# A new order of linear attention, joined row sums and one joint choice of experts in a two-layer hybrid block

## The diff under test

Four things change in the tail. The second accumulator is no longer added onto the first by VectorE after the last chunk: TensorE sums both, in one accumulation. In the linear attention, ScalarE copies the last four value chunks out before it takes the exponentials of the keys, TensorE makes the last four query chunks before it transposes the keys, the transposed keys go through four banks in turn, and the context product of a chunk follows its transposes. The four bias products of a chunk become one product. The two best experts are picked for all 32 tiles at once, on the logits with the first pick masked, and the gate comes from one exponential of their difference; the first three tiles of experts and the router's products are threaded between the transposes, before the gates.

```diff
 # ScalarE
-                q_exponentials(range(HCH // 2))
+                for c in range(HCH, NCH):
+                    values1(c)
+                    if c < HCH + 2:
+                        q_exponentials([c - HCH])
 
                 act.wait_ge(s_k1x, b + 1)
                 for half in (1, 0):
                     kh = K[:, half * HALF * P:(half + 1) * HALF * P]
                     nc.scalar.activation(kh, kh, ACT.Exp, bias=SMALL[:, 8:9],
                                          accum_out=KSUM[:, half:half + 1]).then_inc(s_k1e, 1)
-                for c in range(HCH, NCH):
-                    values1(c)
-                q_exponentials(range(HCH // 2, HCH))
+                q_exponentials([2])
                 for i, c in enumerate(k_order):
                     act.wait_ge(s_kT, b * NCH + i + 1)
-                    nc.scalar.activation(KT[:, c * CH:(c + 1) * CH], BK[c], ACT.Copy).then_inc(s_kTc, 1)
-                q_exponentials(range(HCH, NCH))
+                    nc.scalar.activation(KT[:, c * CH:(c + 1) * CH], BK[1 + i % HCH], ACT.Copy).then_inc(s_kTc, 1)
+                    if 3 + i < NCH:
+                        q_exponentials([3 + i])
...
 # VectorE
-                        if c == 1 and ready is s_y0:
-                            dve.wait_ge(s_zero, b + 1)
-                            merge(b * NCH + NCH, 1, True)
...
+                dve.sem_inc(s_merge, 2)
                 onto_x_and_normed(s_y0, s_x0, 0)
...
-                q_summed(slice(0, HCH - 1))
+                q_summed(slice(0, 1))
                 q_shifted(range(HCH, NCH))
-                q_summed(slice(HCH - 1, HCH))
+                q_summed(slice(1, HCH))
...
+                def one_hot(best, onehot):
+
+                    mix_link(v.reduce_max(best, L[:, :, :], X_AX))
+                    mix_link(v.tensor_tensor(onehot, L[:, :, :], over(best), ALU.is_equal))
                     mix_link(v.tensor_tensor(onehot, onehot, rank, ALU.mult))
                     mix_link(v.reduce_max(top, onehot, X_AX))
                     mix_link(v.tensor_tensor(onehot, rank, over(top), ALU.is_equal))
...
+                def best_two():
+
+                    l = L[:, :, :]
+                    mix_link(v.tensor_tensor(l, l, RB[:, :].unsqueeze(1).to_broadcast([P, T, EXPERTS]), ALU.add))
+                    one_hot(first, OH[:, :, :])
+                    mix_link(v.scalar_tensor_tensor(l, OH[:, :, :], MASKED, l, ALU.mult, ALU.add))
+                    one_hot(other, TK[:, :, :])
+                    v.tensor_tensor(ratio, other, first, ALU.subtract).then_inc(s_rt, 1)
+
+                def gates():
+
+                    oh, tk, g = OH[:, :, :], TK[:, :, :], G32[:, :, 0:EXPERTS]
+                    dve.wait_ge(s_rte, b + 1)
+                    mix_link(v.tensor_scalar(top, ratio, 1.0, None, ALU.add))
+                    mix_link(v.reciprocal(first, top))
+                    v.tensor_tensor(oh, oh, over(first), ALU.mult)
+                    mix_link(v.tensor_tensor(ratio, ratio, first, ALU.mult))
+                    mix_link(v.tensor_tensor(tk, tk, over(ratio), ALU.mult))
                     mix_link(v.tensor_tensor(g, oh, tk, ALU.add))
 
-                    v.tensor_tensor(rows(GT, half), g, over(rows(RY, half)), ALU.mult).then_inc(s_gate, 1)
+                    v.tensor_tensor(GT[:, :, :], g, over(RY[:, :]), ALU.mult).then_inc(s_gate, 1)
...
                 logits(0)
                 half_statistics(1)
-                probabilities(0)
-                pick(0, 2, OH)
-                second(0)
-                gates(0)
                 deviations(mix_link, 1)
-                logits(1)
-                gates_out(0)
-
-                combine(0)
-                probabilities(1)
-                pick(1, 2, OH)
-                combine(1)
-                second(1)
-                combine(2)
-                gates(1)
-                gates_out(1)
-                combine(3)
+                mix_link(logits(1))
+                best_two()
+                gates()
+                for half in range(2):
+                    gates_out(half)
+                for c in range(HCH):
+                    combine(c)
 # TensorE
+                def last_sums():
+
+                    after = b * NCH + NCH
+                    pe.wait_ge(s_adds, after * ADDS + ADDS0)
+                    pe.wait_ge(s_free, after * DADDS + FREE0)
+                    pe.wait_ge(s_zero, b + 1)
+                    for h in range(H):
+                        mm(SM[D * h:D * h + D, :], ONES[:, 0:D], ACC[:, 1, h * CH:(h + 1) * CH], stop=False)
+                    for h in range(H):
+                        last = mm(SM[D * h:D * h + D, :], ONES[:, 0:D], DACC[:, h * CH:(h + 1) * CH], start=False)
+                    last.then_inc(s_sum, 1)
...
                     project(3)
-                    sums(b * NCH + NCH, 1, SM)
+                    last_sums()
                     project(4)
                     project(5)
...
+                for c in range(HCH, NCH):
+                    pe.wait_ge(s_v1c, b * NCH + c + 1)
+                    token_major(c, WQKV1[:, 0:C], s_q1)
+
+                def context(i):
+
+                    pe.wait_ge(s_kTc, b * NCH + i + 1)
+                    c = k_order[i]
+                    for t in range(c * TPB, (c + 1) * TPB):
+                        last = mm(BK[0][:, 0:C], KT[:, t * P:(t + 1) * P], V[:, t, :],
+                                  start=(t == k_order[0] * TPB), stop=(t == (k_order[-1] + 1) * TPB - 1))
+                    return last
+
                 for i, c in enumerate(k_order):
                     if i % HCH == 0:
                         pe.wait_ge(s_k1e, b * 2 + i // HCH + 1)
 
-                    if c >= HCH:
-                        pe.wait_ge(s_v1c, b * NCH + c + 1)
+                    if i < HCH:
+                        pe.wait_ge(s_q1s, b * NCH + i + 2)
                     else:
-                        pe.wait_ge(s_q1s, b * NCH + c + 1)
-                    transposes(BK[c], lambda t: K[:, t * P:(t + 1) * P], c).then_inc(s_kT, 1)
-                for c in range(HCH, NCH):
-                    pe.wait_ge(s_kTc, b * NCH + c - HCH + 1)
-                    token_major(c, WQKV1[:, 0:C], s_q1)
-
-                pe.wait_ge(s_kTc, b * NCH + NCH)
-                for t in range(T):
-                    last = mm(BK[0][:, 0:C], KT[:, t * P:(t + 1) * P], V[:, t, :], start=(t == 0), stop=(t == T - 1))
+                        pe.wait_ge(s_kTc, b * NCH + i - HCH + 1)
+                    transposes(BK[1 + i % HCH], lambda t: K[:, t * P:(t + 1) * P], c).then_inc(s_kT, 1)
+                    if i >= HCH - 1:
+                        context(i - HCH + 1)
+                for i in range(HCH + 1, NCH):
+                    last = context(i)
                 last.then_inc(s_ctx, 1)
...
-                for c in range(HCH, NCH):
-                    second(c)
+                second(HCH)
+                second(HCH + 1)
+                pe.wait_ge(s_zc, b * (2 * NCH) + NCH + HCH)
                 route(0)
-                for c in range(HCH, NCH):
-                    turned(c)
                 route(1)
+                second(HCH + 2)
+                route(2)
+                second(HCH + 3)
+                route(3)
+                turned(HCH)
+                turned(HCH + 1)
+                expert(0, 0)
+                turned(HCH + 2)
+                expert(0, 1).then_inc(s_ex, 1)
+                turned(HCH + 3)
+                pe.wait_ge(s_zc, b * (2 * NCH) + NCH + HCH + 1)
+                expert(1, 0)
+                pe.wait_ge(s_zc, b * (2 * NCH) + 2 * NCH)
+                route(HCH)
+                route(HCH + 1)
+                expert(1, 1).then_inc(s_ex, 1)
+                route(HCH + 2)
+                route(HCH + 3)
+                for part in range(2):
+                    last = expert(2, part)
+                last.then_inc(s_ex, 1)
...
-                    for t in range(TPB):
-                        last = mm(BK[7 * (c // HCH)][:, t * C:(t + 1) * C], GTT[:, c, :], EB[:, t, :])
-                    last.then_inc(s_ebm, 1)
...
+                    mm(BK[7 * (c // HCH)], GTT[:, c, :], EB[:, :, :].rearrange("p t c -> p (t c)")).then_inc(s_ebm, 1)
```

More of the change, by code:

```diff
@@ L44 @@
 MAGIC = 0x5F3759DF
+MASKED = -3.0e38
 STEPS = 2 * T
@@ L119 @@
 PER = C // G
-MIX_LINKS = 141
+MIX_LINKS = 115
 def hybrid_kernel(nc, x, w_qkv0, w_out0, b_out0, w_qkvT, w_outT, b_out1, gn_w, gn_b, router_w, router_b,
@@ L213, in hybrid_kernel @@
         L = sb("L", [P, T, EXPERTS])
-        PR = sb("PR", [P, T, EXPERTS])
         OH = sb("OH", [P, T, EXPERTS])
@@ L625, in _ @@
                     nc.scalar.activation(part, BK[c], ACT.Copy).then_inc(s_x1, 1)
[L626 to L632, removed]
+                for c in range(NCH):
                     transposed(1, c)
-                routed(0)
-                for c in range(HCH, NCH):
-                    transposed(1, c)
-                routed(1)
```

(61 more changed lines are left out.)

## The computation

```python
# layer 0: x = x + conv_attention(group_norm(x))
q, k, v = split(gn(x) @ w_qkv); q = q / norm(q, tokens); k = k / norm(k, tokens)
x = x + softmax(10 * q @ k.T) @ v @ w_out + b_out
# layer 1, linear attention: t = t + attention(layer_norm(t))
q = softmax(q, channels) * d ** -0.5
k = softmax(k, tokens)
context = k.T @ v                       # per head, 32 x 32
out = W_out @ (context @ q) + b_out     # then normalised over the whole image
t = t + normalised(out) * gn_w + gn_b
# layer 1, experts: z = layer_norm(t)
p = softmax(z @ router_w + router_b)
top_p, top_i = top_k(p, 2); top_p = top_p / sum(top_p)
t = t + sum over the 2 picked e of top_p[e] * (z @ expert_w[e] + expert_b[e])
```

## Where the time went without the edit

| what | value |
|---|---|
| time, median of 3 runs | 3043.8 us |
| profiled execution: its time, its span | 3042.56 us, 3040.7 us |
| TensorE (PE) busy | 2873.7 us, 95% |
| VectorE (DVE) busy | 2574.7 us, 85% |
| ScalarE (ACT) busy | 2411.2 us, 79% |
| GpSimd (POOL) busy | 711.9 us, 23% |
| mean granted TensorE clock | 0.981 |
| chain that ended last | PE 84%, DVE 8%, ACT 5% |

### One profiled run, no edit

The page is one execution under the profiler, slowest core; times in us unless marked ns, Lnnn a source line. Parts: engine busy times, 40 slices in busy tenths (PEclk is TensorE's granted clock), DMA queues, the critical chain, the costliest instruction groups (busy, mean ns, idle before and its releaser), DMA issues.

```text
span 3040.7 us, 52573 instructions
## 1 busy us (share of the span) xinstructions
PE 2873.7 (95%) x20414; PEld 1005.8 (33%) x20414; DVE 2574.7 (85%) x3687; ACT 2411.2 (79%) x3141; POOL 711.9 (23%) x726
## 2 busy tenths in 40 slices
PE   6999999989899999998889999999898999999988
PEld 3222222275422222227532222223743222222474
DVE  5888889878888888887888888898788888888877
ACT  4999999843799999975479999997448999999634
POOL 1122222113412222211432222121153222122115
PEclk9999999998999999999999999999999999999999
DMA  2655565500165555550026555554003555555400
GB/s 86 117 112 106 109 114 113 104 1 14 56 119 107 111 113 109 111 98 1 15 72 117 112 111 111 106 104 92 1 21 61 110 111 112 102 108 109 77 1 28
DMA packets 72081, 257.03 MB, mean 85 GB/s; under 512 B 8160, under 2 KB 10240, under 8 KB 71808
## 3 DMA queue, kind: packets, MB, share of 16 engines
q0 software_dynamic: 64512, 234.91, 40.9%
q1 hardware_dynamic: 7296, 18.51, 1.6%
HBM read 10.12 MB, written 8.39 MB: 6 GB/s over the span
## 4 chain that ended last, share of the span: by engine, by line
PE 84%; DVE 8%; ACT 5%; issue 2%; POOL 1%; SPq 0%; DMA 0%; POOLq 0%; DVEq 0%; ACTq 0%
PE BK L1134 82%; ACT EA L559 2%; DVE X L1103 2%; ACT KE L559 2%; PE BK L1139 2%; DVE MXS L953 1%; DVE ST L679 1%; ACT K L610 1%; POOL KE L484 1%; ACT SMC L548 0%; DVE KE L711 0%; DVE RU L673 0%; DVE RU L672 0%; DVE XT L836 0%; DMA XN<-in_x 0%
## 5 line engine op out<-in xcount | busy, mean ns | idle before, releaser
L889 DVE TENSOR_TENSOR XT<-XT,KE 128x512 f32<-128x512 f32 x1344 | 1573.0, 1227 | 148.9 <-ACT KE L559 146.5
L559 ACT ACTIVATE KE<-BK 128x512 f32<-128x512 f32 (+1 forms) x1536 | 1490.6, 1023 | 129.9 <-PE BK L1134 34.1
L1134 PE MATMUL BK<-Q,K 32*128 32x512 f32 x8192 | 1167.9, 640 | 18.5 <-ACT KE L559 12.2
L1134 PE MATMUL BK<-KE,V 128*32 128x512 f32 x6144 | 815.1, 604 | 5.3 <-ACT SMC L548 5.3
L443 POOL DMA_DIRECT2D RM<-EA x448 | 392.8, 957 | 1506.9 <-ACT EA L559 650.6
L1134 PEld LDWEIGHTS BK<-Q,K 32*128 32x128 f32 x8192 | 320.0, 183 | 874.7 <-ACT KE L559 626.6
L559 ACT ACTIVATE EA<-BK 128x512 f32<-128x512 f32 (+1 forms) x512 | 497.5, 1026 | 26.5
L1134 PEld LDWEIGHTS BK<-KE,V 128*32 128x32 f32 x6144 | 125.4, 108 | 582.7 <-issue 533.0
L1134 PE MATMUL BK<-EA,V 128*32 128x512 f32 x2048 | 272.7, 604 | 0.0
L1134 PE MATMUL BK<-WEXP,XT 128*128 128x512 f32 x512 | 246.0, 628 | 13.9 <-DVE X L1103 13.9
L647 ACT ACTIVATE RM<-BK,GT 128x128 f32<-128x128 f32 x512 | 145.5, 368 | 137.3 <-PE BK L1134 137.3
(11 more groups left out here) (182 smaller groups left out, 1803.1 us busy)
## 6 DMA issues: line engine op xcount, KB each, us to landing
RM<-EA POOLq DMA_DIRECT2D x224, 768.0 KB, 6.7
RM<-EA POOLq DMA_DIRECT2D x224, 256.0 KB, 3.3
XN<-in_x SPq DMA_DIRECT2D x16, 512.0 KB, 6.1
out<-X SPq DMA_DIRECT2D x16, 512.0 KB, 2.6
WEXP<-in_L_ffn_expert_w SPq DMA_DIRECT2D x1, 512.0 KB, 6.8
CONST<-in_consts SPq DMA_DIRECT2D x1, 384.0 KB, 5.7
WQKV<-in_L_conv_w_qkv SPq DMA_DIRECT2D x1, 192.0 KB, 2.3
WQKV<-in_L_attn_W_qkv SPq DMA_DIRECT2D x1, 192.0 KB, 5.9
```

Of the source, the lines that this page charges most:

```text
L559: nc.scalar.activation(exps(jt, p), scored(c * T + jt, p).rearrange("p a n -> p (a n)"), ACT.Exp, scale=SCALE0).then_inc(s_exp, 1)
L889: v.tensor_tensor(acc, acc, exps(jt, p), ALU.add).then_inc(s_adds, 1)
L1134: return nc.tensor.matmul(o, lhsT, rhs, start=start, stop=stop, skip_group_check=shared)
```

## Expected

The prediction took TensorE to bound the kernel, busy 95% of the span. Gains of 2.35 + 4.5 + 1.5 = 8.35 us per image, 33 us in all, gave 3010 us, with a range of 2993 to 3029 us.

## Measured

The edit saved 1.0% of the run time.

The kernel after takes 3013.1 us, the median of 4 runs (3010.06 to 3014.32), against 3043.1 us (4 runs) for the kernel before: a ratio of 0.990, with a 95% interval of 0.9888 to 0.9912. The profiled execution took 3014.32 us, with a span of 3012.5 us (3040.7 us before). The forecast was 3010 us, in a range of 2993 to 3029 us.

The account below looks back on a forecast made before the run.

Parts of the forecast that it names:

- VectorE's addition of the second accumulator goes away: End of layer 0: TensorE takes over the sum with four more products in idle time, gaining the whole 2.35 us per image.
- the linear attention gains 4.5 us: Linear attention: query products run during ScalarE's exponentials, context follows by chunk, ending at about 1409.6 instead of 1414.1; 4.5 us gained.
- The forecast's 3.6 us: Linear attention, new order: the transposes TensorE has left from 1398.6, some 3.6 us, besides 7.3 us of context.
- the experts gain 1.5 us: Experts' stage: first combination later, but routing work that broke up the first half gone; 1.5 us gained, uncertain by 3 us.
- 4.5 us forecast: Experts' stage: picking for all tiles at once delays the first combination by about 4.5 us, with three expert tiles ready.
- one bias product in place of four brings next to nothing: Experts: the single bias product has the same 512 columns as the four, which took 1.05 us, so next to no gain.
- The rival: After the joint gates: TensorE's first tiles run at half speed, losing 10 us per image, about 3057 us; slower given 0.05.

## Looking back

### Why the prediction was right

The forecast was 3010 us and the time is 3013.1 us. The main cause of the gain is the stretch between the end of layer 0 and the context of the linear attention, which became 6.5 us shorter in the mean of the images, 25.9 us of the 30. The larger part is the new order of the linear attention, in which TensorE's wait ahead of the key transposes fell from 3.53 to 0.33 us. In runs in which TensorE's clock stayed at full speed through the whole stretch, two parts make up 5.5 us of the gain: 56.3 us for the old code (with useless products in TensorE's waits, which hold the clock up), 54.0 us without VectorE's addition of the accumulators, 50.8 us with the new order as well (again with useless products). So the row sums are worth 2.3 us per image and the new order of the linear attention 3.2 us. The rest, about 1 us per image, is TensorE's clock: the kernel before lost some 2.5 us of this stretch to it and the kernel after some 1.6 us.

- Forecast: VectorE's addition of the second accumulator goes away, and its 2.35 us count whole. Right at its place: the normalised tokens come 2.25 us earlier. But it was wrong that the whole of it reaches the end in this kernel. In the second image the key products behind it then took 4.75 us instead of 3.91 us, at the lower clock. With the addition alone put back the first stretch became 1.6 us longer per image, and the kernel took 3015.8 us, 2.6 us more in all four images together, which is not clear of the runs' scatter; the experts behind it, with the same code, ran 0.6 us per image faster.
- Forecast: the linear attention gains 4.5 us, since the query products run while ScalarE takes the exponentials and TensorE then has only 3.6 us of transposes and 7.3 us of context left. The mechanism was right: from the last value products to the end of the context TensorE ran with hardly a gap, in 18.7 us against 23.1 us. Of those 4.5 us some 3.2 us were a wait of TensorE for ScalarE (3.53 us before, 0.33 us after) and about 1.3 us the lower clock behind that wait, at which the key transposes took 5.03 us; with the clock at 1.00 the same transposes took 3.77 us. The forecast's 3.6 us took full clock for granted. That the size came out is in part luck, for two errors cancel. The value copies, put ahead, delay the key exponentials: at full clock they begin 36.4 us after the output products instead of 34.7 us, 1.7 us that the forecast did not count. In turn the context ends 14.4 us after they begin, not the 15.9 us of the forecast, because the first half of the transposes runs under the second half of the exponentials. With the old order put back alone, the kernel took 3027.4 us, 14 us more, of which some 6 us lie in the experts, whose code was the same. With the context in one piece behind the transposes it took 3019.1 us.
- Forecast: the experts gain 1.5 us, uncertain by 3. They gained 0.6 us in the images 2 to 4 and 2.6 us in the first. In the second image the first combination came 5.0 us later (4.5 us forecast), and the combinations then took 5.6 us less, 62.9 us for 68.5 us. But with the old routing and experts put back the kernel took 3012.9 us, as fast as with the new ones, and the stage itself was 0.4 us longer per image: this part is worth next to nothing, although it took 27 of the 36 us off VectorE. VectorE was not what the chain waited for in the second half of the stage, TensorE was, with 7.03 us of products per chunk of four tiles.
- Forecast: one bias product in place of four brings next to nothing. So it is: 0.86 us from its start to the next product, against 0.90 us for the four.
- The rival, TensorE coming out of the wait for the gates at the low clock and losing 10 us per image by it (3056 us by its own sum, where the forecast has 3057), did happen in kind: an idle 7.15 us, and then expert instructions of 0.94 us instead of 0.44 us. It was too short to turn the result: of the stage only some 10 us of gates, bias products and experts ran slow.

The total came out near the forecast partly by balance. The three parts undone one at a time give back 14.2, 2.6 and 0 us, 17 of the 30 us. What is missing lies in the clock, which falls at other places in each variant. Of the first stretch the kernel after lost 1.6 us per image to it, the kernel before 2.5 us, but the kernels with the linear attention, the addition or the experts put back only some 0.4, 0.9 and 0.9 us (an estimate from 54.4, 54.0 and 51.7 us as measured and 54.0, 53.0 and 50.8 us at full clock, where the 53.0 us are the sum 50.8 + 2.25). The kernel with the old linear attention put back ran that very code 2.1 us faster per image than the kernel before did, at a granted clock of 1.00 instead of 0.92 in the second image. If the clock never fell, 22 of the 30 us (four times 5.5) would stay in the first stretch; for the experts that is open, since no run held the clock at 1.00 through them.

### What to carry to other kernels

Where a tail of short stages hands the work from engine to engine, look for the products that TensorE could already make while it waits, and put them into the wait: they shorten the chain and hold the clock up at once. Before an edit is priced by undoing it, compare the granted clock of the untouched stretches in both traces; if it differs, the parts need not add up. A few useless products in a wait show what the clock costs, but a gain in one stretch can be lost in the next, so the end time decides.

### What the runs showed of the hardware

Useless work made the kernel before faster: eight products of 512 columns per image, whose results nobody reads, took it from 3042.3 to 3029.9 us. Behind TensorE's wait of 4.87 us for the normalised tokens the clock was 0.92 as far as the context; with that wait and the next one filled it was 1.00. Three such products in the kernel after held the clock at 1.00 as far as the weights of the linear attention, and then the router's stretch ran at 0.82 instead of 0.93, so the time stayed at 3011.9 us. The Trainium skill, "TensorE: Matmul & The Clock Gate", section "HAM oscillation", tells of a kernel whose bursts each start slow behind a wait; the runs here agree, with 3.78 us for four expert instructions behind the wait for the gates, and 7.03 us for sixteen later on.
